# A graph-attention layer and its mixture of experts on eight cores: another order of the attention stage

## The chip, the cores and the metric

The kernel runs on the 8 cores of one Trainium2 chip. Each core takes one batch element and works alone; the cores share nothing but the weights that they read. A core has five engines with queues of their own: TensorE (PE in the profile), VectorE (DVE), ScalarE (ACT), GpSimd (POOL) and SyncE (SP), which issues most of the transfers. The metric is the device time of the slowest core, in microseconds (us).

## What is computed

`x` is (8, 1024, 128), `adj` is (1024, 1024) of 0 and 1, one for all batch elements. With LayerNorms without weights around it:

```python
xn = layernorm(x)
q, k, v = (xn @ W.T + b for W, b in ((Wq, bq), (Wk, bk), (Wv, bv)))      # 4 heads of 32
scores = clip(q @ k.T / sqrt(32), -10, 10)            # per head, 1024 x 1024
scores = where(adj == 0, -10, scores)                 # keys in 8 chunks of 128
attn = softmax(scores, over the 128 keys of a chunk)  # one softmax for each chunk
ctx = sum over chunks of attn @ v_chunk
out = layernorm(ctx @ Wo.T + bo + xn) * gamma + beta
x = x + out
# the FFN: 8 experts of 128 -> 256 -> 128, two of them per row
z = layernorm(x); gates = z @ Wg + bg + bias
comb = softmax over the two largest gates, 0 elsewhere
x = x + sum over e of comb[e] * (relu(z @ W1[e] + b1[e]) @ W2[e] + b2[e])
```

## The kernel before

The queries are cut into 2 halves of 512 (QC), the keys into 8 chunks of 128 (TB). A **group** g is one half of the queries and one chunk of the keys; there are 16, groups 0 to 7 for the first half. Keys lie on the partitions, queries along a row, so that a softmax over a chunk's keys is a sum over partitions, which TensorE makes with a matmul of ones.

For one group, `scores(g, pair)` multiplies two heads at a time into one of two score tensors in PSUM (`sc[0]`, `sc[1]`, one for each pair). `clip(g, pair)` on VectorE clamps a pair and puts the mask on in the same instruction. `exp(g, pair)` on ScalarE follows, then `sums(g)` (TensorE, into `pden`), `ln_sums` and `one_over_sums` (ScalarE: 1/s as exp(-ln s)), `context(g)` (TensorE, into `pctx[g % 2]`), `normalise(g)` (VectorE: context times 1/s, named part_ctx) and `add_context(g)` (GpSimd: adds it to the half's context `ctxs`).

The mask reaches VectorE as a bound: `make_bound` turns two chunks of `adj` at a time, in place, from 0 and 1 into -0.5 and +0.5 (8 instructions). The scores are scaled so that the limits -10 and 10 are -0.5 and 0.5, and a clamp is min(max(score, -0.5), bound).

Queries and keys are multiplied as pairs of a rounded upper part and a lower part (`q_hi`, `q_lo`), stacked along the partitions in `stack_q` and `stack_k`. The first half of the rows is stacked by matmuls (`turn_heads`) and copies, the second half by way of DRAM (`stack_end` on SyncE: two writes to qk_parts, then four loads). Keys 4 to 7 (groups 4 and 12 on) need stack_k's second half, the queries of groups 8 to 15 need stack_q's. SyncE issues w2, the second weights of the experts, in four pieces behind these loads. `weight_parts(n)` on GpSimd splits two experts' weights (w_hi, w_lo): n from 0 to 3 for w1, 4 to 7 for w2. All SyncE's transfers share one queue.

The first half of the queries is finished while the second is under way: `out_project(0)` (needs all additions of the first half), `residual(0)` and `stats2(0)` on VectorE, the norms, `stats3(0)`, `turn_x2(0)` (transpose), `copy_x2(0)`, `gates(0)`, and the twelve steps `choose` of the top-2 selection, whose result is `comb`. The FFN stage cannot spread its weights before comb of its half is there. `up`, `spread_weight` and `down` are its matmuls.

The order is written out by hand, engine by engine, in a loop over i: in turn i, TensorE issues scores of group i and sums and context of group i - 2; VectorE clamps group i and normalises group i - 3. Every engine works its own list in order; a semaphore that it waits for holds all that stands behind. In the loop before, TensorE puts sums between the two pairs of scores, and VectorE's normalisation stands between the two clamps up to turn 10, and ahead of both from turn 11 (NORM_FIRST).

## Time and profile before

| | us |
|---|---|
| median of 3 runs | 172.99 (171.57 to 177.8) |
| the profiled execution, its own time | 172.17 |
| its span (slowest core, core 4) | 170.3 |
| spans of the eight cores | 164.6 to 170.3 |
| busy: TensorE, VectorE, ScalarE, GpSimd | 138.4, 124.7, 105.0, 81.5 |

The span goes from the first to the last instruction of the slowest core; the execution's time has some 2 us more around it. Busy time is an average over stages with different limits, so the table says little on what a change in one stage is worth. Matmul ends are modelled, so TensorE's figure overstates. The slowest core starts its attention stage at 20.5 us of the span and has the first half's comb at 107.8.

### The profile page before, as it was taken

Reading aid. Unit: us, or ns where it says so; the run is one execution under the profiler, and the core shown is the slowest. Engines: PE = TensorE matmul, PEld = TensorE weight load, DVE = VectorE, ACT = ScalarE, POOL = GpSimd, SP = SyncE. Lnnn points to the kernel's source line nnn. Section 1 sums busy time; section 2 is a strip of 40 time slices with the busy share of each in tenths; the row PEclk is TensorE's granted clock in tenths of the full one; section 3 lists DMA queues with packets and bytes.
Section 4 is the critical chain, followed back from the end, with each engine's and each line's share of the span. In section 5 each row is a group of like instructions: output and inputs, shape, how many; then the busy total and the mean of one; then the engine's idle time right before and its main releaser. Section 6 shows DMA issues by size and latency. Waiting matters only on the chain. (4 is left out here: it accounts for less than half of the span.)

```text
span 170.3 us, 2089 instructions; the slowest of 8 cores (164.6 to 170.3 us)
## 1 busy us (share of the span) xinstructions
PE 138.4 (81%) x646; PEld 75.2 (44%) x646; DVE 124.7 (73%) x212; ACT 105.0 (62%) x171; POOL 81.5 (48%) x83
## 2 busy tenths in 40 slices
PE   6439968499977999757956879799199999999992
PEld 6425625122222222312211226578078776778760
DVE  0257796399998885965455639599977985899991
ACT  3123635678859788337727695583664878768751
POOL 7101999000599435150199423266539535244670
PEclk9965999969999999996597899999855999999999
DMA  4699973969600000000000000039200008500001
GB/s 114 131 297 340 331 257 123 243 188 212 220 5 2 4 0 0 0 2 0 0 0 4 0 0 0 5 35 259 80 2 0 0 4 235 195 5 0 0 0 62
DMA packets 6554, 14.28 MB, mean 84 GB/s; under 512 B 752, under 2 KB 1408, under 8 KB 6416
## 3 DMA queue, kind: packets, MB, share of 16 engines
q1 hardware_dynamic: 6256, 13.68, 27.4%
q10 hardware_dynamic: 288, 0.48, 1.5%
q8 instruction: 5, 0.08, 0.3%
q14 instruction: 5, 0.04, 0.1%
HBM read 12.55 MB, written 1.61 MB: 83 GB/s over the span
## 5 line engine op out<-in xcount | busy, mean ns | idle before, releaser
L696 ACT ACTIVATE probs<-clipped 128x1024 f32<-128x1024 f32 x32 | 33.7, 1054 | 26.4 <-DVE clipped L877 26.3
L425 POOL TENSOR_TENSOR hid_lo<-weighted,hid_hi 128x512 fp32r<-128x512 f32 x21 | 29.4, 1413 | 25.3 <-ACT hid_hi L790 25.3
L877 DVE SCALAR_TENSOR_TENSOR clipped<-scores,adj 128x1024 f32<-128x1024 f32 x32 | 38.1, 1214 | 0.3 <-PE scores L480 0.3
L335 POOL TENSOR_TENSOR ctxs<-ctxs,part_ctx 128x512 f32<-128x512 f32 x14 | 17.9, 1278 | 29.4 <-DVE part_ctx L892 29.4
L480 PE MATMUL scores<-stack_q,stack_k 128*128 128x512 f32 x64 | 25.4, 481 | 7.6 <-DVE clipped L877 7.1
L480 PEld LDWEIGHTS scores<-stack_q,stack_k 128*128 128x128 f32 x64 | 10.4, 203 | 35.8 <-DVE clipped L877 20.6
L492 PE MATMUL pden<-probs,ones 128*32 128x512 f32 x128 | 18.8, 659 | 8.1 <-ACT lnden L703 5.2
L782 ACT ACTIVATE relu<-scores,consts 128x512 f32<-128x512 f32 x32 | 20.2, 684 | 7.2 <-PE scores L598 7.1
L504 PE MATMUL pctx<-probs,v 128*32 128x512 f32 x128 | 18.8, 662 | 0.0
L790 ACT ACTIVATE hid_hi<-weighted 128x512 fp32r<-128x512 f32 x32 | 18.4, 632 | 0.1
L892 DVE TENSOR_TENSOR part_ctx<-pctx,rden 128x512 f32<-128x512 f32 x14 | 9.6, 686 | 9.8 <-issue 7.4
L1070 DVE TENSOR_TENSOR weighted<-relu,spread 128x512 f32<-128x512 f32 x24 | 16.3, 727 | 0.2 <-ACT relu L782 0.2
L1078 DVE TENSOR_TENSOR hid_lo<-weighted,hid_hi 128x512 fp32r<-128x512 f32 x11 | 14.0, 1283 | 2.1 <-ACT hid_hi L790 2.0
L598 PE MATMUL scores<-x_hi,w_hi 128*128 128x512 f32 x32 | 13.5, 423 | 0.0
L598 PE MATMUL scores<-x_lo,w_hi 128*128 128x512 f32 x32 | 13.1, 410 | 0.0
L598 PE MATMUL scores<-x_hi,w_lo 128*128 128x512 f32 x32 | 13.1, 410 | 0.0
L631 PE MATMUL pden<-hid_hi,w_hi 128*128 128x512 f32 x32 | 11.5, 442 | 0.0
L634 PE MATMUL pden<-hid_lo,w_hi 128*128 128x512 f32 x32 | 11.1, 420 | 0.1
L340 POOL TENSOR_SCALAR w_hi<-w_raw 128x512 fp32r<-128x512 f32 x8 | 5.8, 730 | 10.2 <-DMA w_raw<-in_w 10.2
L342 POOL TENSOR_TENSOR w_lo<-w_raw,w_hi 128x512 fp32r<-128x512 f32 x8 | 10.3, 1284 | 0.7
L631 PE MATMUL pden<-hid_hi,w_lo 128*128 128x512 f32 x32 | 10.6, 413 | 0.0
L709 ACT ACTIVATE rden<-lnden 128x512 f32<-128x512 f32 x16 | 9.9, 618 | 0.0
(147 smaller groups left out, 199.8 us busy)
## 6 DMA issues: line engine op xcount, KB each, us to landing
adj<-in_adj SPq DMA_DIRECT2D x8, 512.0 KB, 13.8
spread<-comb_rows_dram SPq DMA_DIRECT2D x12, 256.0 KB, 4.9
w_raw<-in_w SPq DMA_DIRECT2D x1, 1024.0 KB, 13.7
stack_k<-qk_parts SPq DMA_DIRECT2D x4, 256.0 KB, 4.1
stack_q<-qk_parts SPq DMA_DIRECT2D x4, 256.0 KB, 5.5
w_raw<-in_w SPq DMA_DIRECT2D x4, 256.0 KB, 7.3
xall<-in_x SPq DMA_DIRECT2D x2, 256.0 KB, 6.1
out_dram<-lnden SPq DMA_DIRECT2D x4, 128.0 KB, 1.8
```

The source lines that it names most:

```text
L335: pool.tensor_tensor(ctxs[qc][:, :], ctxs[qc][:, :], part_ctx[g % 2][:, :], ALU.add).then_inc(s_add, 1)
L425: pool.tensor_tensor(hid[n % HIDS][1][:, k, :], act_m[n % HIDS][:, k, :], hid[n % HIDS][0][:, k, :].bitcast(F32), ALU.subtract).then_inc(( ...
L480: q = pe.matmul(sc[pair][:, i, :], stack[1][:, h, P * k:P * (k + 1)], stack[0][:, h, QC * qc:QC * (qc + 1)], start=True, stop=True)
L492: q = pe.matmul(pden[DH * h:DH * (h + 1), :], ones[:, :], probs[g % 3][:, h, :], start=True, stop=True)
L504: q = pe.matmul(pctx[g % 2][DH * h:DH * (h + 1), :], v[:, k, DH * h:DH * (h + 1)], probs[g % 3][:, h, :], start=True, stop=True)
L598: q = pe.matmul(sc[n % 2][:, k, :], w[:, e, cols], x[:, :], start=(at == 0), stop=(at == 2))
L631: pe.matmul(pden[:, :], w[:, e, P * k:P * (k + 1)], hi[:, k, :], start=False, stop=False)
L696: act.activation(probs[g % 3][:, heads, :], clipped[g % 2][:, heads, :], ACT.Exp, scale=CLIP / HALF)\
L782: act.activation(act_r[n % 2][:, k, :], sc[n % 2][:, k, :], ACT.Relu, bias=b1[:, e * HC + k:e * HC + k + 1]).then_inc(s_relu, 1)
L790: act.activation(hid[n % HIDS][0][:, k, :], act_m[n % HIDS][:, k, :], ACT.Copy).then_inc(s_hh, 1)
L877: dve.scalar_tensor_tensor(out=clipped[g % 2][:, heads, :], in0=sc[pair][:, :, :], scalar=-HALF, in1=bound[:, qc, k, :].unsqueeze(1).to_br ...
L1070: dve.tensor_tensor(act_m[n % HIDS][:, k, :], act_r[n % 2][:, k, :], weight, ALU.mult)\
```

## The change

It reorders the attention stage on all engines, in six parts:

- TensorE issues both pairs of scores of a group in a row, then sums and context of group i - 2. The projections that stood together after group 1 (v of both halves, q of the second half) are spread: k after group 0, v after groups 1 and 2, q after group 4.
- VectorE does both clamps of a turn, then the normalisation. residual(0) and stats2(0) move from turn 11 to between the clamps of turn 12, stats3(0) from turn 13 to 15; the top-2 steps come after the last normalisation. The first half of x is centred before the statistics of the second.
- The eight make_bound go from VectorE to GpSimd, in a row ahead of its loop. There the bound is +0.5 where adj is 0, since GpSimd compares with is_equal. The sign of the scores is turned with the query scale, the clamp becomes max(min(score, 0.5), bound), and exp has the scale -20.
- The first half's two norms (`norm`) go from ScalarE to GpSimd: one instruction of subtraction and multiplication for each of four tiles. The two shift instructions before each go away.
- GpSimd's order: residual terms, then the weight splits one in a turn (2 to 9), then pick_rows and b2.
- All of adj is loaded ahead of w1.

```diff
-Q_SCALE = float(DH) ** -0.5 * HALF / CLIP
+Q_SCALE = -float(DH) ** -0.5 * HALF / CLIP
...
@@ SyncE
-            for i in range(2):
+            for i in range(ADJ_LOADS):
                 load_adj(i)
             sp.dma_start(w_raw[:, :, :], t["w1"]).then_inc(s_w1, 16)
-            for i in range(2, ADJ_LOADS):
-                load_adj(i)
...
@@ GpSimd
+            def norm(to, of, mv, rstd, ready, done):
+
                 pool.wait_ge(ready, 1)
+                for n in range(TC):
+                    q = pool.tensor_scalar(to[:, n, :], of[:, n, :], mv[:, n, 0:1], rstd[:, n:n + 1],
+                                           ALU.subtract, ALU.mult)
+                q.then_inc(done, 1)
...
+            def make_bound(i):
+
+                qc, k = chunk_of(i * ADJ_KT)
+                pool.wait_ge(s_adj[i], 16)
+                pool.tensor_scalar(bound[:, qc, k:k + ADJ_KT, :], adj[:, qc, k:k + ADJ_KT, :], 0, HALF,
+                                   ALU.is_equal, ALU.subtract).then_inc(s_bound, 1)
...
-            for n in range(W_PIECES):
-                weight_parts(n)
+            for i in range(ADJ_LOADS):
+                make_bound(i)
...
             for i in range(G + LAG_NORM):
...
+                if 2 <= i < 2 + W_PIECES:
+                    weight_parts(i - 2)
+                if 6 <= i < 6 + W_PIECES:
+                    weight_parts(W_PIECES + i - 6)
+                if i == 10:
+                    pick_rows()
...
+                if i == 13:
                     rstd_of(mv2[:, :, :], rstd2[:, :], s_mv2, 1, s_eps2, s_r2)
+                    norm(res, res, mv2, rstd2, s_r2, s_ctr)
+                if i == 14:
                     scale_and_add()
+                if i == 16:
                     rstd_of(mv3[:, :, :], rstd3[:, :], s_mv3, 1, s_eps3, s_r3)
+                    norm(x2, xall[:, 0:TC, :], mv3, rstd3, s_r3, s_x2)
                 if i >= LAG_NORM:
                     add_context(i - LAG_NORM)
...
@@ TensorE
+            for i in range(G + LAG_PV):
+                if i == 17:
+                    turn_x2(0)
+                if i < G:
                     scores(i, 0)
+                    scores(i, 1)
+                if i == 0:
+                    project(1, 1, misc)
+                if i == 1:
+                    project_v(0, pctx[1])
+                if i == 2:
+                    project_v(1, pctx[0])
+                if i == 4:
+                    project(0, 1, misc)
                 if i >= LAG_PV:
                     sums(i - LAG_PV)
...
@@ ScalarE
-                if i == 16:
+                if i == 17:
                     copy_x2(0)
...
@@ VectorE
             stats1(0, 0)
             stats1(0, 1)
             mean_var1(0)
+            norm1(0)
             stats1(1, 0)
-            norm1(0)
...
+                if i < G:
+                    clip(i, 0)
+                if i == 12:
+                    residual(0)
+                    stats2(0)
+                if i < G:
+                    clip(i, 1)
+                if i == 0:
+                    lower_part(1, 1, misc, 3)
+                if i == 4:
+                    lower_part(0, 1, misc, 4)
+                if i == 15:
+                    stats3(0)
+                if i >= LAG_NORM:
+                    normalise(i - LAG_NORM)
                 if i == 17:
                     lower_x2()
...
-                if i == 17:
-                    for step in range(AFTER_EXP):
+                if i == 18:
+                    for step in range(BEFORE_EXP):
                         choose(0, step)
```

VectorE's list at the end of the attention stage, from the statistics of the third LayerNorm (L904 before, L887 after) to the first step of the selection (logit). `clipped` is a clamp, `part_ctx` a normalisation. Before:

```order
L904 BN_STATS st<-xall 128x6 x4
L908 BN_AGGR mv<-st 128x2 x4
L892 TENSOR_TENSOR part_ctx<-pctx,rden 128x512
L877 SCALAR_TENSOR_TENSOR clipped<-scores,adj 128x1024 x2
L892 TENSOR_TENSOR part_ctx<-pctx,rden 128x512
L877 SCALAR_TENSOR_TENSOR clipped<-scores,adj 128x1024 x2
L892 TENSOR_TENSOR part_ctx<-pctx,rden 128x512
L944 TENSOR_TENSOR x_lo<-x2s,x_hi 128x512
L892 TENSOR_TENSOR part_ctx<-pctx,rden 128x512
L960 TENSOR_TENSOR logit<-misc,gate_bias 128x32
```

and after:

```order
L860 SCALAR_TENSOR_TENSOR clipped<-scores,adj 128x1024 x2
L887 BN_STATS st<-xall 128x6 x4
L891 BN_AGGR mv<-st 128x2 x4
L875 TENSOR_TENSOR part_ctx<-pctx,rden 128x512 x3
L927 TENSOR_TENSOR x_lo<-x2s,x_hi 128x512
L875 TENSOR_TENSOR part_ctx<-pctx,rden 128x512
L943 TENSOR_TENSOR logit<-misc,gate_bias 128x32
```

The statistics stood three groups before the end and now follow the last clamps; the last normalisation stands ahead of logit, where it stood among the later steps.

GpSimd's list around the splits of w2 (`w_hi`, `w_lo`) and the additions (`ctxs`), up to the second LayerNorm's rstd (`mv<-mv`). Before:

```order
L335 TENSOR_TENSOR ctxs<-ctxs,part_ctx 128x512
L356 TENSOR_TENSOR pick<-ident 16x1024
L335 TENSOR_TENSOR ctxs<-ctxs,part_ctx 128x512
L340 TENSOR_SCALAR w_hi<-w_raw 128x512
L342 TENSOR_TENSOR w_lo<-w_raw,w_hi 128x512
L335 TENSOR_TENSOR ctxs<-ctxs,part_ctx 128x512
L340 TENSOR_SCALAR w_hi<-w_raw 128x512
L342 TENSOR_TENSOR w_lo<-w_raw,w_hi 128x512
L335 TENSOR_TENSOR ctxs<-ctxs,part_ctx 128x512 x4
L340 TENSOR_SCALAR w_hi<-w_raw 128x512
L342 TENSOR_TENSOR w_lo<-w_raw,w_hi 128x512
L306 TENSOR_SCALAR mv<-mv 128x4
```

and after, from add_context(6) on (four turns of w_hi, w_lo, ctxs stand right ahead of it, those of w2):

```order
L345 TENSOR_SCALAR w_hi<-w_raw 128x512
L347 TENSOR_TENSOR w_lo<-w_raw,w_hi 128x512
L340 TENSOR_TENSOR ctxs<-ctxs,part_ctx 128x512
L361 TENSOR_TENSOR pick<-ident 16x1024
L340 TENSOR_TENSOR ctxs<-ctxs,part_ctx 128x512
L345 TENSOR_SCALAR b_hi<-b_raw 16x128
L347 TENSOR_TENSOR b_lo<-b_raw,b_hi 16x128
L340 TENSOR_TENSOR ctxs<-ctxs,part_ctx 128x512
L303 TENSOR_SCALAR mv<-mv 128x4
```

Two splits of w2 stood between additions of the first half and two later; now all four stand there, each ahead of an addition, and pick_rows ahead of the last one that out_project(0) needs.

## Rows read from the trace of the kernel before

**Rows 1.** Who waited for whom: engine and tile, releaser, us in total, times, longest

```profile
PEld scores L480 <- DVE clipped L877: 20.6, 15, 3.3
```

**Rows 2.** Timeline of PE, groups 3 and 4: start, duration, instruction

```profile
39.61 0.73 PE L480 MATMUL scores<-stack_q,stack_k 128*128 128x512 f32 x2
...
41.27 0.73 PE L480 MATMUL scores<-stack_q,stack_k 128*128 128x512 f32 x2
```

**Rows 3.** Timeline of DVE and ACT, a late group; idle time before in brackets

```profile
93.19 0.69 DVE L892 TENSOR_TENSOR part_ctx<-pctx,rden 128x512 f32<-128x512 f32 x1 [2.00 <-issue]
93.80 2.40 DVE L877 SCALAR_TENSOR_TENSOR clipped<-scores,adj 128x1024 f32<-128x1024 f32 x2
...
97.43 0.62 ACT L709 ACTIVATE rden<-lnden 128x512 f32<-128x512 f32 x1
...
98.14 0.69 DVE L892 TENSOR_TENSOR part_ctx<-pctx,rden 128x512 f32<-128x512 f32 x1 [1.94 <-ACT rden L709]
```

**Rows 4.** Timeline, from the first LayerNorm to the first clamp

```profile
7.14 0.21 ACT L671 ACTIVATE rstd<-mv 128x4 f32<-128x4 f32 x1
...
9.20 1.10 DVE L837 TENSOR_SCALAR xn<-xall,mv,rstd 128x128 f32<-128x128 f32 x4
...
12.66 0.69 DVE L865 TENSOR_SCALAR adj<-adj 128x1024 f32<-128x1024 int32 x1 [1.55 <-DMA adj<-in_adj]
...
20.49 0.62 PE L480 MATMUL scores<-stack_q,stack_k 128*128 128x512 f32 x2
...
21.30 1.63 DVE L865 TENSOR_SCALAR adj<-adj 128x1024 f32<-128x1024 int32 x1
```

**Rows 5.** Timeline of POOL: one- and two-input instructions, and the small pow

```profile
16.47 0.62 POOL L340 TENSOR_SCALAR w_hi<-w_raw 128x512 fp32r<-128x512 f32 x1 [10.15 <-DMA w_raw<-in_w]
...
24.73 2.37 POOL L386 TENSOR_TENSOR xn<-xn,out_bias 128x1024 f32<-128x1024 f32 x1
...
42.58 1.29 POOL L335 TENSOR_TENSOR ctxs<-ctxs,part_ctx 128x512 f32<-128x512 f32 x1 [12.99 <-DVE part_ctx L892]
...
88.76 1.03 POOL L308 TENSOR_TENSOR rstd<-mv,neghalf 128x4 f32<-128x4 f32 x1
```

**Rows 6.** Timeline of SP's issues of stack_q and w2, and POOL's wait for stack_q

```profile
35.72 2.20 SPq L261 DMA_DIRECT2D stack_q<-qk_parts  x4
37.97 4.43 SPq L275 DMA_DIRECT2D w_raw<-in_w  x4
...
45.96 1.88 POOL L356 TENSOR_TENSOR pick<-ident 16x1024 fp32r<-16x1024 f32 x1 [2.10 <-DMA stack_q<-qk_parts]
```

**Rows 7.** Landing of the loads by tile: stack_k first, then stack_q

```profile
DMA to landing us min/median/max: 3.3/4.1/4.8
...
DMA to landing us min/median/max: 3.2/5.5/8.3
```

**Rows 8.** Timeline, from group 12 to the last step of the selection

```profile
70.19 0.73 PE L480 MATMUL scores<-stack_q,stack_k 128*128 128x512 f32 x2
...
70.11 0.69 DVE L897 TENSOR_TENSOR res<-misc,xn 128x512 f32<-128x512 f32 x1
...
72.04 1.19 DVE L877 SCALAR_TENSOR_TENSOR clipped<-scores,adj 128x1024 f32<-128x1024 f32 x1
...
97.95 0.48 ACT L715 ACTIVATE x<-xall,shift,rstd 128x128 f32<-128x128 f32 x1
...
99.64 0.66 PE L523 MATMUL misc<-ident,x 128*128 128x128 f32 x4 [0.98 <-ACT x L715]
...
107.61 0.19 DVE L989 TENSOR_TENSOR comb<-comb 128x32 f32<-128x32 f32 x1
```

**Rows 9.** Stretches of 2 us: busy time by engine, granted clock; then PE's timeline there

```profile
88.00:90.00 2.00, 0.00 (x0) 0.00 (x0) 2.00 (x7) 0.00 (x0) 1.65 (x4) 1.00 0.00 0
...
92.00:94.00 2.00, 2.00 (x9) 0.35 (x2) 0.81 (x2) 1.10 (x2) 1.50 (x3) 0.50 0.03 8
...
91.78 1.94 PE L492 MATMUL pden<-probs,ones 128*32 128x512 f32 x8 [0.93 <-ACT lnden L703]
93.65 1.22 PE L480 MATMUL scores<-stack_q,stack_k 128*128 128x512 f32 x2
```

106 lines of the change are left out of this document (18 added, 88 removed).

## The prediction, made before the changed kernel was run

> **What bounds the kernel now.** I read who waits for whom first: TensorE's sequencer waits 20.6 us in all for VectorE's clamps [rows 1]. Every such wait lies in the attention stage, from 20.49 [rows 4] until after the turn of x2 at 99.64 [rows 8]. The experts' stage behind it has none, and the change leaves its code alone.
>
> The timeline gives the price of a group when nothing waits: one half (a pair of scores, 0.67, then four matmuls of sums or of context, 0.99) takes 41.27 - 39.61 = 1.66 us, so a group takes 3.32 [rows 2]. The late groups take 98.14 - 93.19 = 4.95 [rows 3]. The reader sees VectorE stand 2.00 us idle before the normalisation: it waits for ScalarE's reciprocal (97.43), which stands behind the exp of the clamp just made, and only then come the next clamps. It is a loop in series: normalisation 0.61, clamps 2.40, exp and reciprocal 1.94.
>
> **The late loop.** With both clamps ahead of the normalisation, the reciprocal of group i - 3 stands at the end of ScalarE's turn i - 1, and is done some 1.4 us before VectorE has finished clamp (i,1). Per group VectorE has 2.40 + 0.61 = 3.0 us of work and ScalarE about as much, both under TensorE's 3.32. Each score bank is clamped while sums and context (2.0) run, so nothing else in the loop is longer. A plain group now goes at 3.32.
>
> **Start.** ScalarE's rstd is ready at 7.35, but VectorE centres the first half only at 9.20, behind statistics of the second half, which had to land first [rows 4]. In the new order it starts at about 7.4. All behind it comes 1.7 us earlier, group 0 at 18.8. The third mask bound, 1.63 us at 21.30 between the last stack copy and the first clamp, leaves VectorE [rows 4]: the first clamp goes from 22.9 to 19.7.
>
> Stepping each engine's new order forward with these durations, groups 1 to 7 start at 21.1, 25.9, 31.9, 35.2, 39.5, 43.5 and 47.2. Two stalls stay in them: at group 2 the exp stands behind the sums and a v copy, and at group 4 VectorE waits for q_hi.
>
> **The bounds on GpSimd.** Eight one-input instructions of 1024 columns. The nearest row of that kind, w_hi, takes 0.62 us for 512 columns [rows 5]: 1.24 each. The upper bound is the two-input instruction of 1024 columns, 2.37. The first piece has landed by 12.66 [rows 4], so the eight end between 22.6 and 31.7. I take 1.24, the nearest kind, or the pace of the landings. The residual terms (2 x 2.37) and three weight parts (0.62 + 1.29 each) follow, until 33.1 to 42.2. GpSimd's next instruction waits in any case for part_ctx of group 1, at 42.2. So the bounds cost nothing, up to 2.4 us apiece.
> The Trainium skill (GPSIMD Engine Reference, 3.1 Elementwise and 4.1 Engine selection) advises VectorE for elementwise work and gives 1.8 cycles an element at 1.2 GHz as GpSimd's best case. By it a bound would take 1.54 us, an estimate from the page, and the end would be the same.
>
> **What the spread projections delay.** q of the second half is now projected at group 4: q_hi done at 40.8, q_lo at 41.6. Two writes to DRAM and four loads follow. Before, the loads were issued from 35.72, the second expert weights (w2) right behind them, and GpSimd saw stack_q complete at 45.96: 8.3 us for the slowest load [rows 6, 7]. stack_k, with no such traffic behind it, took at most 4.8. Now the loads are issued from 42.9 and the last at 44.2; it lands between 49.0 and 52.5. Group 8 would want it at 47.2 + 3.32 = 50.5. Since w2 is still issued right behind, I take 52. Price: 1.5 us, from 0 to 2.
>
> **What then holds GpSimd.** w2's first piece is issued behind stack_q and lands at 52 too, by the same rows. In the new order its split stands ahead of add_context(3), and three more splits follow, one before each addition; then come pick_rows and add_context(7). out_project(0) waits for add_context(7), and TensorE issues nothing past it. From 52: 4 x (0.62 + 1.29 + 1.29) + 1.88 + 1.29 = 16.0 [rows 5, 6], so out_project starts at 68.0 and, with its 1.1, group 12 at 69.2. Without this chain TensorE would get to it at 52 + 4 x 3.32 = 65.3. GpSimd's 3.2 us per group is just inside the period, so it does not catch up. Before, group 12 started at 70.19 [rows 8]. **Of 3.6 us of lead at group 7 (50.8 before) only 1.0 is left.**
>
> **From group 12 to comb.** Let group 12 start at 0. residual and its statistics (72.04 - 70.11 = 1.93, [rows 8]) stand between its two clamps and put group 14 at 7.9 and group 15 at 11.3. The third norm's statistics follow clamp (15,1), until 15.7; add_context(12) ends at 17.7; rstd takes 1.3 (its pow alone 1.03, [rows 5]); four norms on GpSimd 1.2: at least the 0.62 of 512 columns in one instruction, at most ScalarE's four of 0.48 [rows 5, 8], and I take the middle. So x2 is turned at 20.4; before, at 99.64 - 70.19 = 29.45. Minus 9.0.
> The end of the stage is worse than before: sums(15), 1.0, and ln of group 15, 0.6, now stand ahead of copy_x2, and context(15), 1.0, with the last normalisation ahead of the top-2 steps (the normalisation itself stood inside them before and only changes place). Before, comb was ready 107.8 - 99.64 = 8.2 us after the turn [rows 8]; now 10.8. Plus 2.6. Together minus 6.4; from comb to the end nothing is moved.
>
> **Sum.** 1.0 + 6.4 = 7.4 us off the profiled execution's 172.17: 164.8, so **165 us**. The median of the runs shown, 172.99, is 0.8 above that execution; I add nothing for it. About 2% (3.5 us) is what a measurement of this kernel can tell from no change.
>
> **Costed at nothing, with the cover.** The second LayerNorm's norms on GpSimd (off ScalarE, at most 4 x 0.48): covered by groups 13 and 14; if not, up to 2. w1 loaded last: GpSimd comes to it only after the bounds and the residual terms; if late, it eats the 9 us that GpSimd then waits. stack_k lands near 33, wanted by group 4 at 35.2; if 4.8 is not enough, 1 us.
>
> **Rivals.**
> A, the transfers are early (stack_q like stack_k, w2 soon behind): no wait at groups 8 and 12. Group 12 starts at 47.2 + 5 x 3.32 + 1.1 = 64.9; gain 5.3 + 6.4 = 11.7, 160.5 us. For it speak stack_k's landings; against, the only loads with w2 behind them, up to 8.3. Chance 0.14.
>
> B, the clock takes part of the gain. The granted clock was 1.00 (2.4 GHz) while TensorE stood idle in 88 to 90 and 0.50 (1.2 GHz) in 92 to 94, after it had resumed [rows 9]; four sums took 1.87 there and a pair of scores 1.22, so such a group costs 6.2 where 3.3 is the price. The new order leaves three idle stretches: before group 8 (1.5; its price falls into GpSimd's slack), before out_project (2.7) and before x2 is turned (3.1). One slow group after group 12, +2.9, and a slow tail, +1.5: 169.2 us. Slow groups stood there before as well (13, 14), which speaks against a net loss. Chance 0.17.
> The rule of the Trainium skill (TensorE: Matmul & The Clock Gate, Part 1), that idleness brings the lower rate back, speaks for this rival; rows 9 agree with it. The other way, the shorter idle stretch before the first projections (2.3 us instead of 4.1) may keep the full clock there: up to -1.9.
>
> C, the other side: GpSimd compares int32 far slower than its rows are. Up to add_context(7) it has 31 us of work behind the bounds: out_project starts at 12.7 + 8d + 31. At d = 2.4 that is 63 and hidden, from d = 3.1 it delays, at d = 4.0 it eats the whole gain, and at 5.0 the time is 180. No row near it is over 2.4. Chance 0.06.
>
> D, nothing moves beyond 2%: GpSimd's chain and the end of the stage are each 2 us or more longer than I count. 169.5 to 172. Chance 0.06.
>
> My forecast, 161 to 168: 0.57. The range takes in A's 160.5 and B's 169.2 with a margin: **159.5 to 170**; C and most of D lie outside. Faster by over 2% (under 169.5): 0.14 + 0.57 + two thirds of B = 0.82. Within 2%: 0.12. Slower by over 2%: 0.06.
>
> **What would show each step.** Late groups 3.3 us apart with no idle time before the normalisation: the loop is gone. Centring at 7.4 and a first clamp before 20: the start. Bounds on GpSimd at 1.2 to 1.5 us and its next addition waiting for part_ctx: they are free. TensorE waiting for stack_q's loads before group 8 and for ctxs before out_project: the two late chains; no such waits: rival A. Group 12 to comb in 31 us. I am wrong if the bounds take over 3 us, if groups 13 to 15 are over 4.5 us apart, or if the clock is at 0.5 in more than one group after the twelfth.

## The result: slower by 2.4%, where 4.6% faster was predicted

The changed kernel takes 177.03 us (176.23 to 177.46 in four runs); the kernel before, run beside it, took 173.07. The ratio is 1.0243, with a 95% interval of 1.0149 to 1.0337: that the change makes the kernel slower is clear, that it does so by more than 2% is not. Ratios here and below leave out the executions in which the cores of one die ran longer at a lower clock (here 177.46 of the changed kernel and 177.8 of the kernel before). Predicted were 165 us and a range of 159.5 to 170. The profiled execution of the changed kernel took 176.23 us, 4.06 more than that of the kernel before.

The page of the profile after names the engine at once: GpSimd leads the chain that ended last, which held no GpSimd step before.

```profile
span 174.1 us, 2081 instructions; the slowest of 8 cores (171.7 to 174.1 us)
PE 134.6 (77%) x646; PEld 78.4 (45%) x646; DVE 117.2 (67%) x204; ACT 101.5 (58%) x163; POOL 115.0 (66%) x95
POOL 39%; PE 25%; DVE 16%; issue 10%; DMA 6%; ACT 2%; SPq 0%; DVEq 0%; ACTq 0%; POOLq 0%
```

GpSimd is busy for 115.0 us, against 81.5 before. The timeline of core 4 after shows why (start, duration, engine, line, operation, tiles, count; in brackets the idle time before it and what ended it):

```profile
11.46 28.82 POOL L329 TENSOR_SCALAR adj<-adj 128x1024 f32<-128x1024 int32 x8 [5.11 <-DMA adj<-in_adj]
...
45.08 0.64 POOL L345 TENSOR_SCALAR w_hi<-w_raw 128x512 fp32r<-128x512 f32 x1
...
50.93 1.26 POOL L340 TENSOR_TENSOR ctxs<-ctxs,part_ctx 128x512 f32<-128x512 f32 x1
...
82.26 3.15 POOL L311 TENSOR_SCALAR res<-res,mv,rstd 128x128 f32<-128x128 f32 x4
...
93.96 3.14 POOL L311 TENSOR_SCALAR x<-xall,mv,rstd 128x128 f32<-128x128 f32 x4
```

Eight mask bounds took 28.8 us, 3.6 each; I had taken 1.24 and at most 2.37 [rows 5]. The four instructions of a norm took 3.15; I had taken 1.2 and at most 1.92. The rows at 45.08 and 50.93 have the lengths of [rows 5]. So it isn't GpSimd that is slow throughout, but these two kinds.

What followed from it, in the timeline of VectorE and TensorE on core 4:

```profile
52.32 0.69 DVE L875 TENSOR_TENSOR part_ctx<-pctx,rden 128x512 f32<-128x512 f32 x1 [6.14 <-POOL ctxs L340]
53.07 1.94 PE L507 MATMUL pctx<-probs,v 128*32 128x512 f32 x8 [4.99 <-DVE part_ctx L875]
...
59.05 1.19 PE L487 MATMUL scores<-stack_q,stack_k 128*128 128x512 f32 x4
...
62.03 1.20 PE L487 MATMUL scores<-stack_q,stack_k 128*128 128x512 f32 x4
...
71.44 2.05 PE L519 MATMUL misc<-consts,ctxs 128*128 128x128 f32 x8 [3.38 <-POOL ctxs L340]
73.14 1.83 PE L487 MATMUL scores<-stack_q,stack_k 128*128 128x512 f32 x4
74.89 1.07 PE L497 MATMUL pden<-probs,ones 128*32 128x512 f32 x8
...
97.16 1.12 PE L526 MATMUL misc<-ident,x 128*128 128x128 f32 x4 [4.36 <-POOL x L311]
98.20 1.94 PE L497 MATMUL pden<-probs,ones 128*32 128x512 f32 x8
...
110.32 0.61 PE L539 MATMUL misc<-ident,comb 128*40 128x128 f32 x4 [0.27 <-DVE comb L972]
```

VectorE could not write part_ctx of a group until GpSimd had added an older one, and waited 6.14 us. TensorE then waited 4.99 us for VectorE, which had waited for GpSimd, and 3.38 and 4.36 us for GpSimd itself. Between the waits its groups go by at 62.03 - 59.05 = 2.98 us. The rows at 97.16 and 98.20 show the clock as well: the four transposes (1.12) and the eight matmuls of sums (1.94) take nearly twice what they do at the full clock (0.66 [rows 8], and 1.07 at 74.89). The stretches of 4 us on core 4 (busy time of PE, PEld, DVE, ACT, POOL, then the granted clock, the DMA share and GB/s) bear it out:

```profile
88.00:92.00 4.00, 1.84 (x16) 0.34 (x16) 2.42 (x10) 2.50 (x4) 3.25 (x3) 0.96 0.00 0
92.00:96.00 4.00, 0.80 (x4) 0.00 (x0) 0.69 (x1) 0.00 (x0) 3.81 (x6) 0.50 0.00 0
96.00:100.00 4.00, 2.84 (x12) 0.92 (x12) 0.00 (x0) 0.00 (x0) 3.60 (x4) 0.50 0.00 0
100.00:104.00 4.00, 2.21 (x16) 1.99 (x16) 0.69 (x1) 2.09 (x4) 0.00 (x0) 0.50 0.00 0
104.00:108.00 4.00, 4.00 (x14) 1.97 (x7) 2.26 (x4) 0.00 (x0) 1.27 (x1) 0.50 0.00 0
```

TensorE was idle over most of 92 to 96, and from there to 108 the clock stayed at 0.50 (1.2 GHz), over the stretch that decides when comb is ready. It was at 0.50 in 72 to 74 as well, right behind the wait of 3.38: out_project's eight matmuls took 2.05 us, 1.16 in the kernel before.

In the experts' stage the clock falls again in both kernels, but not at the same place. These are the 10 us from 26 to 36 us behind the turn of comb (the four matmuls L539 above, L536 in the kernel before, there at 107.86 on core 4). First the changed kernel on core 4, then the kernel before on core 2 and on core 4:

```profile
136.32:146.32 10.00, 7.42 (x26) 5.58 (x27) 6.81 (x12) 6.82 (x13) 4.62 (x4) 0.83 0.06 15
```

```profile
131.45:141.45 10.00, 7.41 (x26) 5.54 (x27) 6.78 (x12) 6.80 (x13) 4.63 (x4) 0.83 0.24 19
```

```profile
133.86:143.86 10.00, 9.71 (x43) 7.18 (x42) 8.25 (x14) 8.08 (x15) 5.15 (x5) 1.00 0.28 83
```

The stretch from the turn of comb to the end of the span has two lengths, and this clock tells them apart: 63.8 us on the first two cores, 62.4 on the third, although the third stood at 0.50 from 124 to 132, and is none the longer for it. In the kernel before three of the eight cores have the long form (63.7 to 63.9), in the changed kernel seven; the others take 62.1 to 62.5. So core 4's 1.3 us are the difference of two forms that the kernel before had already: core 4 had the short one there and the long one in the changed kernel.

**Where the time went**, core 4 against core 4, each stretch from the start of one instruction to the next:

| stretch | before | predicted | after |
|---|---|---|---|
| start to group 12 | 70.19 | 69.2 | 73.14 |
| group 12 to the turn of x2 | 29.45 | 20.4 | 24.02 |
| turn of x2 to the turn of comb | 8.22 | 10.8 | 13.16 |
| turn of comb to the end of the span | 62.4 | 62.5 | 63.8 |

The sum is 11.2 us over the prediction: 3.9, 3.6, 2.4 and 1.3. The rest up to 11.4 is what lies around the span. Core 4 is one core of eight. In the kernel before they come to group 12 between 64.6 and 70.2, in the changed kernel all between 72.3 and 73.1, since each waits there for GpSimd's additions; on core 4 GpSimd has no idle time from 11.46 until they are done.

### The profile page after: what moved, and what is told of

Its sections match the earlier page's. It is cut to its first block, busy times and chain, and to the rows that moved or that the text cites. A ratio compares the mean times of both kernels' runs of the same rounds, so it can differ in the third digit from the quotient of the medians.

```text
span 174.1 us, 2081 instructions; the slowest of 8 cores (171.7 to 174.1 us)
## 1 busy us (share of the span) xinstructions
PE 134.6 (77%) x646; PEld 78.4 (45%) x646; DVE 117.2 (67%) x204; ACT 101.5 (58%) x163; POOL 115.0 (66%) x95
## 3 DMA queue, kind: packets, MB, share of 16 engines
HBM read 12.55 MB, written 1.61 MB: 81 GB/s over the span
## 4 chain that ended last, share of the span: by engine, by line
POOL 39%; PE 25%; DVE 16%; issue 10%; DMA 6%; ACT 2%; SPq 0%; DVEq 0%; ACTq 0%; POOLq 0%
POOL adj L329 15%; PE scores L599 7%; POOL ctxs L340 7%; PE pden L632 6%; DMA adj<-in_adj 6%; POOL w_lo L347 5%; PE pden L635 3%; POOL w_hi L345 3%; DVE weighted L1044 2%; DVE st L887 2%; POOL res L311 2%; POOL x L311 2%; DVE xall L909 2%; PE misc L533 2%; POOL xall L393 1%
## 5 line engine op out<-in xcount | busy, mean ns | idle before, releaser
L860 DVE SCALAR_TENSOR_TENSOR clipped<-scores,adj 128x1024 f32<-128x1024 f32 x32 | 37.6, 1216 | 10.9 <-PE scores L487 10.8
L329 POOL TENSOR_SCALAR adj<-adj 128x1024 f32<-128x1024 int32 x8 | 28.8, 3634 | 5.1 <-DMA adj<-in_adj 5.1
L487 PE MATMUL scores<-stack_q,stack_k 128*128 128x512 f32 x64 | 22.1, 457 | 5.7 <-DVE clipped L860 4.0
L487 PEld LDWEIGHTS scores<-stack_q,stack_k 128*128 128x128 f32 x64 | 11.5, 205 | 20.8 <-DVE clipped L860 16.0
L497 PE MATMUL pden<-probs,ones 128*32 128x512 f32 x128 | 18.2, 641 | 0.7 <-ACT lnden L704 0.7
L704 ACT ACTIVATE lnden<-pden 128x512 f32<-128x512 f32 x16 | 9.3, 584 | 8.5 <-PE pden L497 8.5
L599 PE MATMUL scores<-x_hi,w_hi 128*128 128x512 f32 x32 | 14.1, 442 | 0.0
L599 PE MATMUL scores<-x_hi,w_lo 128*128 128x512 f32 x32 | 13.6, 425 | 0.0
L599 PE MATMUL scores<-x_lo,w_hi 128*128 128x512 f32 x32 | 13.6, 425 | 0.0
L507 PEld LDWEIGHTS pctx<-probs,v 128*32 128x32 f32 x128 | 3.7, 113 | 19.4 <-DVE part_ctx L875 10.5
L632 PE MATMUL pden<-hid_hi,w_hi 128*128 128x512 f32 x32 | 11.5, 442 | 0.0
L635 PE MATMUL pden<-hid_lo,w_hi 128*128 128x512 f32 x32 | 10.9, 411 | 0.1
## 6 DMA issues: line engine op xcount, KB each, us to landing
w_raw<-in_w SPq DMA_DIRECT2D x1, 1024.0 KB, 16.1
```

Source lines behind the costliest of these rows:

```text
L329: pool.tensor_scalar(bound[:, qc, k:k + ADJ_KT, :], adj[:, qc, k:k + ADJ_KT, :], 0, HALF, ALU.is_equal, ALU.subtract).then_inc(s_bound, 1)
L487: q = pe.matmul(sc[pair][:, i, :], stack[1][:, h, P * k:P * (k + 1)], stack[0][:, h, QC * qc:QC * (qc + 1)], start=True, stop=True)
L507: q = pe.matmul(pctx[g % 2][DH * h:DH * (h + 1), :], v[:, k, DH * h:DH * (h + 1)], probs[g % 3][:, h, :], start=True, stop=True)
L599: q = pe.matmul(sc[n % 2][:, k, :], w[:, e, cols], x[:, :], start=(at == 0), stop=(at == 2))
L632: pe.matmul(pden[:, :], w[:, e, P * k:P * (k + 1)], hi[:, k, :], start=False, stop=False)
L860: dve.scalar_tensor_tensor(out=clipped[g % 2][:, heads, :], in0=sc[pair][:, :, :], scalar=HALF, in1=bound[:, qc, k, :].unsqueeze(1).to_bro ...
```

## The experiments

The theory after the result: GpSimd's time for a one-input instruction depends on its pair of operations, and the chain from the slow ones sets the time; a part of the loss is the clock. The rivals: the int32 input or the scalars read from memory make it slow; or the chain doesn't matter and the order itself is bad. Each run stood beside the kernel before on its own chip, and the ratio is to that one.

### What makes the instruction slow

The kernel before, with these eight instructions issued twice at the end of GpSimd's program (`src` 1024 columns, `one` 128):

```diff
+                ts(dst, src, 2.0, 0.5, ALU.mult, ALU.add)
+                ts(dst, isrc, 2.0, 0.5, ALU.mult, ALU.add)
+                ts(dst, src, 0.0, 0.5, ALU.is_equal, ALU.subtract)
+                ts(dst, isrc, 0, 0.5, ALU.is_equal, ALU.subtract)
+                ts(dst, src, 2.0, 0.5, ALU.subtract, ALU.mult)
+                ts(to, one, 2.0, 0.5, ALU.mult, ALU.add)
+                ts(to, one, rstd2[:, 0:1], mv2[:, 0, 0:1], ALU.mult, ALU.add)
+                ts(to, one, mv2[:, 0, 0:1], rstd2[:, 0:1], ALU.subtract, ALU.mult)
```

> The kernel before, with eight one-input instructions appended twice to GpSimd's list behind its last work; only their durations are read (the run's time is longer by them). In the changed kernel a bound (is_equal, subtract, from int32) took 3.63 us for 1024 columns and a norm (subtract, mult with scalars read from memory) 0.79 for 128, where mult and add took 0.62 for 512. Theory P (the pair of operations decides: mult and add has a quick path): mult, add at 1.24 us from float32 and from int32 alike; is_equal, subtract at 3.6 from both; subtract, mult at about 3.6 too; with 128 columns 0.30 for mult, add and 0.79 for subtract, mult, wherever the scalars come from. Theory I (int32 costs): both int32 rows at 3.6, all float32 rows near 1.24. Theory S (scalars from memory cost): the two 128-column rows with such scalars at 0.79, subtract, mult with constants near 1.24.

Stretches cut around the first three instructions, on core 6 (columns as above; GpSimd's is the fifth of the busy times):

```profile
166.61:167.70 1.09, 0.00 (x0) 0.00 (x0) 0.00 (x0) 0.61 (x2) 1.05 (x1) 1.00 0.00 0
167.70:168.80 1.10, 0.00 (x0) 0.00 (x0) 0.00 (x0) 0.00 (x0) 1.04 (x1) 1.00 0.69 238
168.80:172.50 3.70, 0.00 (x0) 0.00 (x0) 0.00 (x0) 0.00 (x0) 3.63 (x1) 0.58 0.00 0
```

The groups by form (busy, mean ns of one, idle before):

```profile
L443 POOL TENSOR_SCALAR xn<-v 128x1024 f32<-128x1024 f32 x6 | 16.7, 2776 | 1.6 <-PE pden L655 1.2
L443 POOL TENSOR_SCALAR xn<-v 128x1024 f32<-128x1024 int32 x4 | 9.3, 2336 | 0.3
...
L443 POOL TENSOR_SCALAR xn<-v,mv,rstd 128x128 f32<-128x128 f32 x2 | 1.6, 792 | 0.2
L443 POOL TENSOR_SCALAR xn<-v,rstd,mv 128x128 f32<-128x128 f32 x2 | 0.9, 448 | 0.2
L443 POOL TENSOR_SCALAR xn<-v 128x128 f32<-128x128 f32 x2 | 0.6, 298 | 0.2
```

Multiply and add takes 1.05 us on f32 and 1.04 on int32; compare and subtract takes 3.63 on f32. The int32 group holds two of each pair: its mean of 2336 ns is that of 1.04 and 3.63, so the input type costs nothing. The f32 group holds two of each of three pairs; subtract and multiply, the third, is what is left of three times its mean: 8.33 - 1.05 - 3.63 = 3.65 on the same 1024 columns. At 128 columns, scalars from memory cost 0.15 (448 against 298 ns) and the pair 0.34 (792 against 448). Only these three pairs were tried, so which operation of a pair is the slow one stays open. **The pair of operations decides; the type does not, and the memory scalars are the smaller part of a norm.** All three share one row kind on the page, TENSOR_SCALAR: the profile of before could not tell them apart.

### The bounds by multiply and add, or on VectorE

The changed kernel with one instruction rewritten to the same values:

```diff
-                pool.tensor_scalar(bound[:, qc, k:k + ADJ_KT, :], adj[:, qc, k:k + ADJ_KT, :], 0, HALF,
-                                   ALU.is_equal, ALU.subtract).then_inc(s_bound, 1)
+                pool.tensor_scalar(bound[:, qc, k:k + ADJ_KT, :], adj[:, qc, k:k + ADJ_KT, :], -1.0, HALF,
+                                   ALU.mult, ALU.add).then_inc(s_bound, 1)
```

> The changed kernel, with the bound made by other operations on the same engine in the same place: adj x -1 + 0.5 (the same values, since adj is 0 or 1). By theory P a bound takes 1.24 us and the eight end near 24 (the landings' pace): GpSimd is then free at 42, w2's splits start when w2 lands (about 50), out_project starts near 66 to 68 instead of 71.4, group 12 follows at 67 to 69 instead of 73.1, and the whole gains 4 to 6 us: 171 to 173, as fast as before. By theory I the instruction stays at 3.6 us and the time at 177.

Measured: 173.37 us, ratio 1.0007 (0.9968 to 1.0045), 3.7 us less than the changed kernel's 177.03, and just above the 171 to 173 expected. A bound takes 1.04 to 1.05 us, and the last ends at 24.97. TensorE and GpSimd on core 4:

```profile
51.59 1.21 PE L487 MATMUL scores<-stack_q,stack_k 128*128 128x512 f32 x4 [2.06 <-DMA stack_q<-qk_parts]
...
52.26 0.62 POOL L345 TENSOR_SCALAR w_hi<-w_raw 128x512 fp32r<-128x512 f32 x1 [6.04 <-DMA w_raw<-in_w]
...
68.34 1.13 PE L519 MATMUL misc<-consts,ctxs 128*128 128x128 f32 x8 [3.16 <-POOL ctxs L340]
```

With quick bounds the two waits that the prediction had named show themselves: for stack_q at 51.59 (predicted 52) and for ctxs at out_project, 68.34 (predicted 68.0). In the changed kernel the slow bounds had covered the first. The chain between them holds on every core: w2's first piece is split when it has landed, at 49.0 to 52.8, and out_project starts 16.0 to 16.1 us later (predicted 16.0). Its absolute time varies with the landing, 65.0 to 68.8 over the eight cores, so that core 4 comes within 0.4 of the forecast is in part luck.

The other way to take them off GpSimd is VectorE, one bound ahead of the first clamp and one at the end of each of turns 0 to 6:

```diff
-            for i in range(ADJ_LOADS):
-                make_bound(i)
...
+            make_bound(0)
...
+                if i < ADJ_LOADS - 1:
+                    make_bound(i + 1)
```

> The changed kernel, with the eight bounds back on VectorE (one behind the centring, then one at the end of each of turns 0 to 6), GpSimd without them. If the GpSimd backlog that the bounds make is the loss in groups 6 to 12, group 12 starts near 67 to 69 as with quick bounds on GpSimd, and the time is 171 to 173. The rival: the wait comes from w2's transfer and from the splits standing ahead of the additions, whatever the bounds cost; then out_project still waits for ctxs, but from w2's landing, and the gain is 2 us or less.

Measured: 174.71 us, ratio 1.0098 (1.0076 to 1.0119), 2.3 us less than the changed kernel. That is above my 171 to 173, and close to the 2 us that the rival allowed. out_project still waits for ctxs (3.79 us on core 4) from w2's landing, as the rival said, so the bounds' backlog on GpSimd and the splits ahead of the additions both count. Against the quick bounds it is 1.3 slower. VectorE's clamps come later (group 2 starts 7.39 us behind group 0 on core 4, with quick bounds 6.79), out_project starts at 67.3 to 71.3 over the eight cores instead of 65.0 to 68.8, and seven cores have the long form of the last stretch instead of one. Both ways off the slow instruction bring back 2.3 to 3.7 us, so its price is what counts first.

### The norms back on ScalarE

The changed kernel with `shift_of` on GpSimd and the four activations on ScalarE as before, in turns 13 and 16:

```diff
-                    norm(x2, xall[:, 0:TC, :], mv3, rstd3, s_r3, s_x2)
+                    shift_of(mv3, rstd3[:, :], shift3[:, :], s_r3, s_sh3)
...
+                if i == 16:
+                    norm(x2, xall, rstd3, shift3, s_sh3, s_x2)
```

> The changed kernel, with the two norms back on ScalarE (in turn 13 behind the exps, and at the end of turn 16), shift instructions on GpSimd as before. Each norm took 3.15 us on GpSimd where 4 x 0.48 did on ScalarE. If these stand on the path from group 12 to comb, x2 is turned 1.2 to 3 us earlier (both norms count, since the third norm's statistics waited 1.84 us for the first), comb comes 2 to 4 us earlier, and the time is 173 to 175. The rival: the path there is set by the lower clock and the order of sums, ln and copies behind it; then under 1 us.

Measured: 173.25 us, ratio 1.0035 (1.0007 to 1.0063). On core 4 group 12 stood at 73.61 and the turn of x2 at 95.43: 21.8 us instead of 24.0. The wait of stats3 for x1 is gone; VectorE in the changed kernel, then in this one:

```profile
89.31 0.87 DVE L887 BATCH_NORM_STATS2 st<-xall 128x6 f32<-128x128 f32 x4 [1.84 <-POOL xall L323]
```

```profile
88.47 0.86 DVE L898 BATCH_NORM_STATS2 st<-xall 128x6 f32<-128x128 f32 x4
```

Over the eight cores the stretch takes 21.3 to 21.8 us instead of 23.8 to 24.0. So 2.2 to 2.7 of the 3.8 us are the norms; the rest goes with the last stretch, where three cores have the long form instead of seven.

Both edits together:

> The changed kernel with both slow kinds of instruction gone: bounds as adj x -1 + 0.5 on GpSimd, norms on ScalarE. Alone the two gained about 4 us each (177.0 to 173.4 and 173.3). Theory 1 (they lie on two different stretches, groups 6 to 12 and group 12 to comb): the gains add, 169 to 170. Rival (they share one cause, GpSimd's queue, and overlap): 172 to 173. In either case out_project still waits about 3.9 us for ctxs, since the splits of w2 stand ahead of the additions.

Measured: 169.51 us, ratio 0.9812 (0.9752 to 0.9871). Against the changed kernel that is 7.5 us, the sum of the two (3.7 + 3.8). On core 0 the stretches now read 67.82 to out_project (predicted 68.0), 23.4 to the turn of x2 (21.5), 12.7 to the turn of comb (10.8) and 62.5 to the end (62.5). Over the eight cores they are 64.3 to 68.6, 23.4 to 23.5, 11.5 to 13.2, and 62.0 to 62.5 on six, 63.7 and 63.8 on two; that core 0 meets the first and last terms within 0.2 is in part luck. Of the 1.9 in the second, 0.5 is out_project at the low clock (1.61 to group 12 instead of 1.1) and 1.0 is shift_of and ScalarE's four activations (1.65), 2.2 together where I had 1.2 for the norms. The third is the clock. **With both slow kinds of instruction gone the kernel is still 4.5 us above the 165 of the forecast**, so the two prices are not the whole of the error.

### The clock

The changed kernel, with twelve matmuls of no use ahead of the turn of x2, when all clamps are done. TensorE would wait there for the norms:

```diff
+                    pe.wait_ge(s_c, 2 * G)
+                    for m in range(12):
+                        pe.matmul(sc[0][:, m % 2, :], stack[1][:, 0, 0:P], stack[0][:, 0, 0:QC], start=True, stop=True)
```

> The changed kernel with 12 more matmuls of 512 columns (2.6 us of work, results never read) ahead of the turn of x2, where TensorE idles 4.4 us and after which the granted clock is at 1.2 GHz. Theory 1 (the clock, rival B of the prediction: its fall there is a consequence of the idle stretch, and the slow sums, gates and context cost 3 us): the clock stays at 2.4 GHz to comb, the turn of x2 to comb takes 10.5 instead of 13.2 us, and the time falls by 2 to 3. Theory 0 (the clock falls anyway, or the path runs through ScalarE and VectorE): 13 us and the same time.

Measured: 173.35 us, ratio 1.0051 (1.0019 to 1.0083): 3.7 us less, for work added. TensorE's timeline on core 4:

```profile
92.73 4.47 PE L566 MATMUL scores<-stack_q,stack_k 128*128 128x512 f32 x12
97.55 0.66 PE L526 MATMUL misc<-ident,x 128*128 128x128 f32 x4 [0.36 <-POOL x L311]
98.14 1.06 PE L497 MATMUL pden<-probs,ones 128*32 128x512 f32 x8
...
107.91 0.62 PE L539 MATMUL misc<-ident,comb 128*40 128x128 f32 x4 [0.38 <-DVE comb L975]
```

The stretches there:

```profile
92.00:96.00 4.00, 4.00 (x16) 2.62 (x9) 0.84 (x2) 0.28 (x1) 3.81 (x6) 0.57 0.00 0
96.00:100.00 4.00, 2.85 (x18) 1.20 (x16) 0.00 (x0) 0.73 (x2) 3.86 (x4) 1.00 0.00 0
100.00:104.00 4.00, 3.01 (x18) 1.86 (x19) 1.41 (x3) 1.37 (x3) 0.14 (x1) 0.83 0.00 0
104.00:108.00 4.00, 3.62 (x12) 2.54 (x12) 3.61 (x12) 1.38 (x3) 1.28 (x1) 0.74 0.00 0
```

The twelve took 4.47 us and not the 2.6 that I had counted, as the clock was mostly low under them (0.57 in that stretch). The turn of x2 comes no earlier, but the clock is back at 1.00 when it does, and behind it at 0.83 and 0.74 where it was 0.50. The turn takes 0.66 instead of 1.12, the sums 1.06 instead of 1.94, and comb follows after 10.36 us instead of 13.16. Over the eight cores the stretch takes 10.1 to 11.4 us instead of 11.5 to 13.2. That is 2.8 of the 3.7 on core 4; for the rest, seven cores have the short form of the last stretch (62.0 to 62.5), where seven had the long one. The filling changed nothing but TensorE's idle stretch and the clock behind it, so this run shows what the clock costs from the turn of x2 to comb. The third term came to 10.4, where 10.8 was predicted for the full clock. The Trainium skill (TensorE: Matmul & The Clock Gate, Part 1) says that idleness brings the low rate back; here filling the idle stretch took most of the low rate away.

### The late loop by itself

The kernel before, with nothing but the normalisation of the late groups behind both clamps:

```diff
-                if i >= NORM_FIRST:
+                if i >= G:
...
+                if NORM_FIRST <= i < G:
+                    normalise(i - LAG_NORM)
```

> The kernel before with one thing changed: in turns 11 to 15 VectorE normalises behind the two clamps instead of ahead of both. If the loop of normalisation, clamps, exp and reciprocal sets the late groups (4.95 us each), groups 13 to 15 come 3.3 to 3.6 us apart except where VectorE waits for x1 (4.2 us in group 13), comb comes 4 to 6 us earlier and the time is 167 to 169. Rival (what sets the end of the stage is the chain of norms, which keeps its place in the order): comb moves by under 1.5 us and the time stays at 172 to 173.

Measured: 166.48 us, ratio 0.963 (0.958 to 0.968). **One line of the order, moved by itself, is worth 6 us and gives all that the whole change was forecast to give but 1.5.** The turn of x2 comes at 92.69 on core 4 (99.64 before), and comb 8.2 us later, as before. From group 12 to that turn it takes 24.4 to 25.1 us over the eight cores, where it took 29.5 to 29.6: that is 4.3 to 5.1 of the 6, and the rest lies where the cores differ among themselves by more. The time is below the 167 to 169 expected, but the step by which I expected it was not met: groups 13, 14 and 15 start 5.2, 4.3 and 6.3 us behind the one before on core 4 (6.6, 6.5 and 6.8 in the kernel before), not 3.3 to 3.6, and TensorE still waits 1.75 and 1.84 for clamps there.

Then the same with the two pairs of scores in a row on TensorE:

```diff
+                    scores(i, 1)
...
-                if 1 < i < G:
-                    scores(i, 1)
```

> The kernel x9 (before, with VectorE's late normalisations behind the clamps) with one thing more: TensorE does both pairs of scores of a group in a row, then sums, then context, as the changed kernel does. There a plain group took 2.98 us, not the 3.32 that the prediction took from the old order. Theory 1 (each switch between score matmuls and the narrow matmuls of sums and context costs about 0.1 to 0.2 us, and there are half as many): groups in the stretch where nothing waits come 3.0 us apart, and the time falls by 1 to 3 against x9's 166.5. Rival (the old order's sums between the pairs hide the wait for clamps; without it TensorE waits): no gain or a loss.

Measured: 167.92 us, ratio 0.9708 (0.965 to 0.9765): no gain over the run before, where 1 to 3 us had been expected; the two intervals overlap. TensorE on core 4, first in the first half's groups, where VectorE still normalises between two clamps, then in a late one:

```profile
58.28 0.73 PE L480 MATMUL scores<-stack_q,stack_k 128*128 128x512 f32 x2
59.29 0.73 PE L480 MATMUL scores<-stack_q,stack_k 128*128 128x512 f32 x2 [0.28 <-DVE clipped L876]
...
61.80 0.73 PE L480 MATMUL scores<-stack_q,stack_k 128*128 128x512 f32 x2
...
72.22 1.20 PE L480 MATMUL scores<-stack_q,stack_k 128*128 128x512 f32 x4
...
75.20 1.20 PE L480 MATMUL scores<-stack_q,stack_k 128*128 128x512 f32 x4
```

An early group takes 61.80 - 58.28 = 3.52, more than the 3.32 of before [rows 2], since the second pair waits for a clamp that stands behind a normalisation. A late one, with both clamps first, takes 2.98. So pairs in a row gain where both clamps come first and nothing else is waited for, here between groups 13 and 14 alone. Elsewhere they lose: the second pair of group 12, behind residual(0) between the clamps, now waits 2.74 us instead of 1.75, and on five of the eight cores the granted clock is 0.50 in 72 to 74, right behind it. Those five take 26.1 to 27.4 us from out_project to the turn of x2, the three with the clock at 1.00 in 72 to 74 take 24.3 to 24.4, and the run before took 25.3 to 26.1.

### GpSimd's chain ahead of out_project

On top of the version with quick bounds and ScalarE's norms, the pick and two of w2's four splits move behind the additions that out_project(0) waits for; the other two stay ahead of the last of them, each now behind the addition of its turn:

```diff
-SPLIT_W2 = (5, 6, 11, 14)
+SPLIT_W2 = (7, 9, 11, 14)
...
-                if 6 <= i < 6 + W_PIECES:
-                    weight_parts(W_PIECES + i - 6)
...
+                if i in SPLIT_W2:
+                    weight_parts(W_PIECES + SPLIT_W2.index(i))
```

> The kernel x5 with GpSimd's order changed only: each addition ahead of the split of its turn, w2's splits in turns 7, 9, 11 and 14, pick_rows behind turn 12's addition, b2 in turn 15. Theory 1 (step of the prediction: splits ahead of additions hold out_project): the wait of 3.9 us at out_project shrinks to under 1, group 12 starts at 64 to 65 on core 4 instead of 70, and the time is 3 to 5 us under x5's. Rival (group 8 waits for stack_q, or the idle stretch merely moves to the norms, which wait for the same engine): under 1.5 us.

Measured: 167.13 us, ratio 0.9669 (0.961 to 0.9728); 2.4 less than without it, where I had expected 3 to 5. TensorE no longer waits for ctxs, and out_project starts at 61.53 on core 4 (64.94). But the turn of x2 then took 25.2 us from there instead of 23.5, the same on all eight cores: 1.7 of the gain was given back to a longer wait for the norms. Behind it the clock was down, and comb took 12.9 to 13.3 us on the eight cores, where it had taken 11.5 to 13.2.

### The end of the stage

copy_x2 goes ahead of ScalarE's ln of group 15, and six selection steps ahead of the last normalisation:

```diff
+                if i == 17:
+                    copy_x2(0)
...
+                if i == 18:
+                    for step in range(AFTER_EXP):
+                        choose(0, step)
```

> The kernel x6 with the end of the stage as it was before: ScalarE copies x2 ahead of ln of group 15, and VectorE does the first six steps of the selection ahead of the last normalisation. The turn of x2 to comb took 8.2 us before and 13.2 in the changed kernel, of which the order was forecast to cost 2.6. Theory 1: it falls to 9 to 10.5 us and the time by 2.5 to 4 against x6. Rival (the clock at 1.2 GHz in that stretch costs most of the 5 us whatever the order): it stays over 11.5 and the time falls by 1 to 1.5.

Measured: 165.81 us, ratio 0.9585 (0.9528 to 0.9643); 1.3 less, where 2.5 to 4 had been expected. From the turn of x2 to that of comb it now took 10.1 to 10.9 us on seven cores, at the low clock (0.50 in 88 to 96 on core 4), and 8.2 on core 0. That is some 2.7 us less than with the late splits, of the order expected; but in the last stretch seven cores have the long form, where one had it, and 1.3 us go there. Then with sums and context of group 15 ahead of the turn as well, into TensorE's wait:

```diff
-                if i == 17:
-                    turn_x2(0)
...
+                if i == 17:
+                    turn_x2(0)
+                    gates(0)
```

> The kernel x7 with TensorE's last turn changed: sums and context of group 15 ahead of the turn of x2 and the gates, where they stood behind. In x7 TensorE idles 4.8 us before that turn, then does sums, gates and context (1.9, 1.8 and 1.9 us at 1.2 GHz) and the first two experts, so that comb, ready at 97.55, is turned at 99.04. Theory 1 (what stands behind the turn costs its own time): the turn of x2 to the turn of comb falls from 8.2 to 10.7 us now to 7 or less, the time by 2 to 4. Rival (a wait only changes place: the turn of x2 or the top-2 steps set the end): under 1 us.

Measured: 163.27 us, ratio 0.9437 (0.9386 to 0.9487). TensorE's wait before the turn shrank from 4.76 to 2.26 on core 4, and comb followed 8.6 us after the turn there, 7.2 to 9.4 over the eight cores. The time fell by 2.5, within the 2 to 4 expected; the 7 us or less from turn to turn were not reached.

### The norms as early as their inputs

From the version with the late splits: rstd, norms and stats3 one or two turns earlier, the turn of x2 in turn 16, and the end of the stage in the order of before. The last split of w2, b2 and the pick go one to five turns later as well, out of the way of this chain. GpSimd's part, shortened:

```diff
-                if i == 13:
+                if i == 12:
                     rstd_of(mv2[:, :, :], rstd2[:, :], s_mv2, 1, s_eps2, s_r2)
...
-                if i == 16:
+                if i == 14:
                     rstd_of(mv3[:, :, :], rstd3[:, :], s_mv3, 1, s_eps3, s_r3)
```

> Bounds as mult and add, norms on ScalarE, w2's splits behind the additions (x6), and the chain of the two norms as early as its inputs allow: rstd of the second LayerNorm ahead of add_context(9), its norm in turn 12, scale and addition in turn 13, the third LayerNorm's statistics in turn 14, its rstd ahead of add_context(11), its norm in turn 15, the turn of x2 in turn 16, ScalarE's and VectorE's ends as before. Theory 1 (from group 12 on the chain of norms sets comb, not the groups): x2 is turned 16 to 18 us after out_project instead of 25, comb comes 7 to 9 us earlier than in x6 and the time is 157 to 160. Rival (the instructions moved forward delay clamps and exps by as much): over 163.

Measured: 159.36 us, ratio 0.9229 (0.9185 to 0.9273), below the kernel before by 7.7% and below the changed one by 10%. TensorE's timeline on core 4:

```profile
82.72 0.66 PE L525 MATMUL misc<-ident,x 128*128 128x128 f32 x4 [0.99 <-ACT x L715]
...
92.38 0.62 PE L538 MATMUL misc<-ident,comb 128*40 128x128 f32 x4 [2.33 <-DVE comb L983]
```

Two stretches of it, and then the page's chain by engine:

```profile
84.00:88.00 4.00, 3.40 (x24) 1.99 (x21) 3.67 (x4) 1.90 (x4) 3.92 (x5) 1.00 0.00 0
88.00:92.00 4.00, 2.05 (x9) 1.32 (x7) 3.86 (x11) 1.38 (x3) 1.95 (x2) 1.00 0.00 0
```

```profile
PE 45%; DVE 21%; issue 11%; ACT 10%; DMA 9%; ACTq 0%; SPq 0%; DVEq 0%
```

The turn of x2 comes 19.5 to 19.6 us after out_project on every core instead of 25.2 (16 to 18 had been expected), TensorE waits 0.99 for it instead of 4.78, and the clock stays at 1.00 through the selection. comb is turned some 7.5 us earlier than with the late splits alone, and the time lies in the 157 to 160 expected. What each of the moves is worth by itself is not shown. GpSimd is off the chain that ended last, which is TensorE's again.

## Why the prediction was wrong, by its own steps

1. **Late loop, 3.32 us a group.** Right in kind, and 2.98 in size. I had counted two halves at the pace of [rows 2]; the same 20 matmuls of the trace in three blocks instead of four take 0.34 less, in the changed kernel and in a late group of the run with pairs in a row, with the granted clock at 1.00 in both orders. Groups 14 and 15 came 8.2 and 11.1 us behind group 12 (predicted 7.9 and 11.3). The run with the loop alone shows that it was the main lever.
2. **Start.** Centring at 7.24 (predicted 7.4), group 0 at 17.64 (18.8), first clamp at 18.45 (19.7). The centring is right. The 1.2 more go with the clock, which stood at 0.50 from 10 to 16 on core 4 of the kernel before, and now at 0.50 from 10 to 12 and 0.71 from 12 to 14; rival B had named that as its other side. Part is luck of the core: group 0 starts at 17.3 to 20.6 over the eight cores before and at 16.7 to 19.6 now. Groups 1 to 7 came up to 1.5 us ahead of my list, though group 4 waited 1.03 for stack_k, the 1 us that I had costed at nothing.
3. **The bounds on GpSimd cost nothing, 1.24 each and 2.37 at most.** This step failed. They took 3.6, beyond the upper bound, so the upper bound was no bound. I had taken it from a two-input instruction of the same length, and the price from w_hi, whose operations are others [rows 5]. Rival C named the comparison of int32 as the risk; the runs showed that it is the pair of operations and that int32 costs nothing. w_hi multiplies and adds in the code, which no row says. The page of the Trainium skill that I cited there (GPSIMD Engine Reference, 3.1 Elementwise and 4.1 Engine selection) would have given 1.54, an estimate that the measured 3.6 contradicts. Its advice to keep elementwise work on VectorE agrees with the runs for this pair of operations (174.71 against 177.03), and not for multiply and add, with which GpSimd was ahead (173.37). Price of the step, by the rewritten instruction: 3.7 us.
4. **stack_q lands at 52, price 1.5.** Hidden in the changed kernel behind GpSimd; with quick bounds scores at 51.59 wait 2.06 for it. Right.
5. **GpSimd's chain sets out_project at 68.0.** Right once the bounds are quick: 16.0 to 16.1 us from w2's landing on every core, 68.3 on core 4. In the changed kernel, 71.44. My rival C had the formula for that, 12.7 + 8 x 3.63 + 31 = 72.7, but gave it a chance of 0.06. Another 0.5 of the 3.9 is out_project itself, 1.7 to group 12 instead of 1.2, at the clock of 0.50.
6. **Group 12 to the turn of x2 in 20.4, norms at 1.2.** The step failed in the price of the norms. 24.0 were measured: x2's norm is 3.14 - 1.2 = 1.9 longer, and x1 came late by 1.84 behind the other norm, which I had costed at nothing and at most 2. I had again bounded an instruction by others that were not its like: w_hi of the same name on the page, and ScalarE's activation. Back on ScalarE, the run gained 3.8 us in all, 2.2 to 2.7 of them in this stretch.
7. **Turn of x2 to comb in 10.8.** That is the price at full clock; 13.2 were measured on core 4 (11.5 on three others), 10.4 with the clock up in most of it. This was rival B. I had given it 0.17 and put it in place of my forecast, but it does not exclude the others: it came on top. It did not need the slow norms either: with both prices put right TensorE still waited 3.5 us for the turn of x2, and six of the eight cores took 12.7 to 13.2 us behind it. My 10.8 would have been missed with the right prices too.
8. **From comb on nothing moves.** 1.3 us over on core 4, by the long form of the last stretch. In all 13 kernels traced here, the probe aside, eight cores each, that stretch takes 63.6 to 64.0 us where the granted clock is 0.83 over 26 to 36 us behind the turn of comb (42 cases), and 62.0 to 62.6 where it is 1.00 (61 of the other 62; one took 63.2). The forecast took core 4's 62.5 for a fixed term, and it was one of two values that the kernel before had already. Why seven cores of the changed kernel have the long one stays open.

So the sign was lost by several things at once: 3.9 up to group 12, by the bounds with 0.5 of clock in it, 3.6 by the norms, 2.4 by the clock from the turn of x2 to comb, and 1.3 in the last stretch. Each alone would have left the change ahead of the kernel before. Two failed steps, 3 and 6, are one error: prices read from rows whose operations are others. They are worth 7.5 us of the 12 between the changed kernel and the forecast. The 4.5 us that remain with both put right (169.51) are no part of it: the clock behind waits that the forecast itself had (3.9 before out_project, 3.5 before the turn of x2), ScalarE's norms, and the last stretch.

What stays open: what decides on which cores a wait is followed by the low clock. The version with pairs in a row shows it best. On its core 4 comb is turned earlier than in the version with the loop alone (97.96 against 100.91), but its cores lie further apart (159.5 to 166.1 against 160.7 to 164.6), in part by the clock behind the same wait, and the time is that of the slowest.

## What to carry to other kernels

A row prices an instruction only if its operations are the same, not just its kind and shape; where the profile prints no operations, look in the code for what that line issues, and let the range stand open above when none is alike. When a change moves work to an engine with slack, count that engine's whole list up to the next instruction that someone waits for, and name the price per instruction at which the slack is gone. A slow clock is no rival to the other losses but comes on top of them: the price of a new wait of TensorE's should carry the slow stretch that can follow it, taken from rows at the low clock. Where a stretch that nothing changes has two lengths over the cores, compare all cores before a difference of one core is put down to the change.
